# Style-modulated convolutions and a routed FFN on eight cores: new hand order of the early ScalarE and VectorE steps, new searched order behind it, last pair's FFN split 292/512/256

## Chip, cores and metric

One Trainium2 chip, eight NeuronCores, each with its own eighth of the batch and no exchange between cores. The time is the device time in microseconds of the slowest core. The time of the kernel before is the median of three runs, and its profile is one further execution, read on its slowest core.

## What is computed

The input x is 64 batches of 64 channels by 1024 positions, float32. Four layers of one-dimensional convolution with three taps follow each other, their weights scaled per batch by a style vector and normalised; the second doubles the length and blurs, the fourth blurs and halves it:

```
for i, typ in enumerate(('same', 'upsample', 'same', 'downsample')):
    s = style @ mod_w[i].T + mod_b[i]
    weight = SCALE * w[i] * s[:, None, :, None]
    weight = weight * rsqrt(sum(weight * weight, axis=(2, 3)) + EPS)
    out = conv(typ, out, weight) + b[i]            # with the blur for up and down
logits = y @ gate_w.T + expert_bias                # y = out, 64*64 rows of 1024
one_hot = one_hot(argmax(logits))
ffn = y @ W_up.T + (y @ lora_A[e].T) @ lora_B[e].T   # e the row's own expert, rank 8
out = x + ffn
```

## The kernel before, in words

A core has eight batches, worked as four pairs: two batches of 64 channels fill the 128 partitions of a tile. The names carry (i, a): pair i from 0 to 3, batch a of the pair, 0 or 1.

The four convolutions are folded. The first makes H (`first_h` for pair 0, `conv_h` for pair 1, `conv_h_middle` and `conv_h_outer` for pairs 2 and 3) from the style-scaled input XS. The weights of the other three are multiplied into one: a table T (from the fourth layer's blurred weights) gives Q (`first_q`, `make_q`) and Q gives R (`first_r`, `make_r`). Then `first_y` or `conv_y` makes the output Y of the four layers from H and R. `turn_y` transposes Y on TensorE and `yt_out` puts it into YT, the stationary operand of the FFN. For pairs 1 to 3 everything is float32 split into two fp32r parts, HI and LO, and each product is three passes: HI·HI, HI·LO, LO·HI. ScalarE makes the HI part (`split_x`, `scale_t`, `q_split`, `h_split`, `r_split`, `yt_out`, `ffn_hi`), VectorE the LO part by subtraction, in a step of the same name (`ffn_lo` for the FFN's weights WT). Pair 0 uses plain float32 products in the convolutions.

Before pair 0 stands a chain of small steps. `modulate` makes the styles, `square_w`, `sum_w` and `copy_sums` the weights' sums of squares, `demod` multiplies the two, `variances` and `root` and `invert_root` make 1/sqrt, `scales_e3` and `scales_e1_e2` the factors E1 to E3. T0, the first T, waits for E3 and `fill_t_table`; that copies the blurred weights V3R, made by `seed_v3` on ScalarE and `blur_v3` on VectorE. The second layer's blurred weights V1T (`seed_v1`, `blur_v1`) fill the table of R (`fill_r_table`, twice), for which `first_r` waits. Convolutions of the sequence ends go their own small way, `edge_h`, `edge_u`, `edge_v`, `edge_y`, TensorE and VectorE in turn.

The FFN of a pair has 1060 output columns: 4 gate columns, 32 columns of the low-rank factor A and 1024 columns of W_up. They lie in three regions with a PSUM bank each (f0B, f1B, f2B): 292, 384 and 384 columns (REG, L77). `ffn(j, r, first, end)` issues matmuls first to end-1 of the 24 of pair j, region r (8 chunks of the contraction, 3 passes each). After region 0 is complete, `route(j)` picks the expert on VectorE in seven small steps, `turn_z` and `z_out` transpose the picked coefficients, `low_rank(j, r)` adds the low-rank product to each region, and `add(j, r)` adds x and writes rows, which are stored by DMA. Pairs 0 to 2 are stored in one transfer, the last pair in two: what regions 0 and 1 hold when both are added, and region 2 at the very end.

Each engine runs a hand-written list of such steps, in its own order (ScalarE L586 to L683, VectorE L1007 to L1131, TensorE L1360 to L1452); semaphores tie them together. There is no scheduler. SP issues the DMAs in one order with waits between them: part 2, half 1 of the FFN's weights goes only when two of the four `ffn_lo(0, ·)` are done (it reuses their staging memory), the low-rank B and then pair 2's x (`load_x(2)`) when all four are done.

Of the kernel before, what the change touches and what calls it, by code (L numbers as in the profile page):

```python
# [9 lines left out]
ALU = mybir.AluOpType  # L10
# [3 lines left out]
P = 128  # L14
# [6 lines left out]
def adaln_ffn_kernel(  # L21
# [55 lines left out]
    REG = [(0, GA + 2 * P), (GA + 2 * P, 3 * P), (GA + 5 * P, 3 * P)]  # L77

# [8 lines left out]
    with ctx:  # L87
# [206 lines left out]

        def ffn_part(part, r, c0, c1):
            n0, n = REG[r]
            return WT[:, part, c0:c1, n0:n0 + n]
# [11 lines left out]
        def _(sp):  # L309
# [36 lines left out]
            cut = REG[2][0] - GA  # L346
# [40 lines left out]
        def _(act):  # L387
# [201 lines left out]
            seed_v1()  # L589
# [15 lines left out]
            h_columns(0, 0)
            scale_t(1, 1)
            r_from_psum(0, 0)
            ffn_hi(0, 1)
            fill_y_table()
            h_from_psum(0, 1)  # L610
            r_from_psum(0, 1)
            h_columns(0, 1)
            ffn_hi(1, 0)
            split_x(1, 0)
            y_first(0)
            split_x(1, 1)
            q_split(1, 0)
            q_split(1, 1)
            yt_out(0, 0)
            y_first(1)  # L620
            ffn_hi(1, 1)
            yt_out(0, 1)
            ffn_hi(2, 0)
            scale_t(2, 0)
            ffn_hi(2, 1)
            h_from_psum(1, 0)
            r_from_psum(1, 0)
            h_from_psum(1, 1)
            h_columns(1, 0)
            r_from_psum(1, 1)  # L630
            h_split(1, 0)
            h_columns(1, 1)
            r_split(1, 0)
            h_split(1, 1)
            scale_t(2, 1)
            split_x(2, 0)
            y_from_psum(1, 0)
            r_split(1, 1)
            h_middle(2, 0)
            scale_t(3, 0)  # L640
            split_x(2, 1)
            scale_t(3, 1)
            q_split(2, 0)
            yt_out(1, 0)
            y_from_psum(1, 1)
            q_split(2, 1)
            lora_hi()
# [9 lines left out]
            q_split(3, 0)  # L657
            h_columns(2, 1)
            q_split(3, 1)
            h_split(2, 1)  # L660
            y_from_psum(2, 0)
            r_split(2, 1)
            yt_out(2, 0)
            split_x(3, 1)
            r_from_psum(3, 0)
            y_from_psum(2, 1)
            h_middle(3, 0)
            z_out(1)
            r_split(3, 0)
            h_columns(3, 0)  # L670
            yt_out(2, 1)
            h_middle(3, 1)
            h_split(3, 0)
            h_columns(3, 1)
            r_from_psum(3, 1)
            y_from_psum(3, 0)
            h_split(3, 1)
            r_split(3, 1)
# [7 lines left out]
        def _(dve):  # L686
# [144 lines left out]
            def add(j, r):  # L831
# [5 lines left out]
                n0, n = REG[r]  # L837
# [175 lines left out]
            blur_v1()  # L1013
            sum_w()
            sum_s()
            square_s()
            scale_s23()
            variances()
            blur_v3()
            invert_root()  # L1020
            scales_e3()
            scales_e1_e2()
            first_t()
            edge_h_scale()
            blur_v1n()
            q_table_lo()
            first_q()
            scale_t(1, 0)
            edge_biases()
            edge_u()  # L1030
            r_odd_from_psum(0, 0)
            scale_t(1, 1)
# [3 lines left out]
            r_table_lo()  # L1036
            r_odd_from_psum(0, 1)
            ffn_lo(0, 4)
            ffn_lo(0, 6)
            edge_y()  # L1040
            ffn_lo(1, 0)
            split_x(1, 0)
            ffn_lo(1, 2)
            q_split(1, 0)
            yt_out(0, 0)
            q_split(1, 1)
            split_x(1, 1)
            x_differences(2, 0)
            ffn_lo(1, 4)
            yt_out(0, 1)  # L1050
# [3 lines left out]
            r_odd_from_psum(1, 0)  # L1054
            x_differences(2, 1)
            scale_t(2, 0)
            h_differences(1, 0)
            r_sums(1, 0)
            r_odd_from_psum(1, 1)
            h_differences(1, 1)  # L1060
            r_sums(1, 1)
            h_split(1, 0)
            r_split(1, 0)
            split_x(2, 0)
            ffn_lo(1, 6)
            scale_t(2, 1)
            h_split(1, 1)
            y_from_psum(1, 0)
            r_split(1, 1)
            route(0)  # L1070
            split_x(2, 1)
            yt_out(1, 0)
            ffn_lo(2, 6)
            y_from_psum(1, 1)
            lora_lo()
            q_split(2, 0)
            q_split(2, 1)
# [12 lines left out]
            h_from_psum(2, 1)  # L1090
            h_split(2, 0)
            r_split(2, 0)
            r_sums(2, 1)
            q_split(3, 0)
            h_differences(2, 1)
            split_x(3, 0)
            q_split(3, 1)
            h_split(2, 1)
            y_from_psum(2, 0)
            x_differences(3, 1)  # L1100
            r_split(2, 1)
            route(1)
            yt_out(2, 0)
            r_odd_from_psum(3, 0)
            split_x(3, 1)
# [420 lines left out]
```

## Time and profile before

| what | value |
|---|---|
| median of three runs | 113.01 us (112.91 to 113.42) |
| profiled execution, its own time | 113.38 us |
| its span, first to last instruction, slowest core | 111.6 us |
| spans of the eight cores | 110.2 to 111.6 us |
| TensorE busy | 106.7 us, 96% |
| VectorE, ScalarE busy | 81.3 us (73%), 60.6 us (54%) |
| share of TensorE in the chain that ended last | 86% |
| granted TensorE clock | full in all but one core (0.997) |

The chain that ended last is the one view to hold on to: it walks back from the last instruction, at each step to what released it. Where nearly all of it is TensorE, the time is TensorE's work plus its waits, and the ends. A piece there goes from the end of the piece before it to its own end; the timeline shows an instruction's own start and length, in which matmuls overlap.

### The profile page before, as it was taken

Reading aid. Unit: us, or ns where it says so; the run is one execution under the profiler, and the core shown is the slowest. Engines: PE = TensorE matmul, PEld = TensorE weight load, DVE = VectorE, ACT = ScalarE, POOL = GpSimd, SP = SyncE. Lnnn points to the kernel's source line nnn. Section 1 sums busy time; section 2 is a strip of 40 time slices with the busy share of each in tenths; the row PEclk is TensorE's granted clock in tenths of the full one; section 3 lists DMA queues with packets and bytes.
Section 4 is the critical chain, followed back from the end, with each engine's and each line's share of the span. In section 5 each row is a group of like instructions: output and inputs, shape, how many; then the busy total and the mean of one; then the engine's idle time right before and its main releaser. Section 6 shows DMA issues by size and latency. Waiting matters only on the chain.

```text
span 111.6 us, 1968 instructions; the slowest of 8 cores (110.2 to 111.6 us)
## 1 busy us (share of the span) xinstructions
PE 106.7 (96%) x715; PEld 101.9 (91%) x715; DVE 81.3 (73%) x190; ACT 60.6 (54%) x113; POOL 3.7 (3%) x26
## 2 busy tenths in 40 slices
PE   6997999999999999999999999999999999999990
PEld 6876789998998999999999999999999999999980
DVE  3138899979769999999999995998997803512301
ACT  5149897989699494689248635596526130200000
POOL 5001000002000000000000000000000000000000
PEclk9999999999999999999999999999999999999999
DMA  3799999978600000280047000000007500084021
GB/s 84 109 267 285 296 308 315 328 189 261 206 9 6 0 0 0 28 349 0 6 151 210 15 0 6 0 0 0 3 0 214 157 10 0 0 225 151 18 106 70
DMA packets 4185, 12.23 MB, mean 110 GB/s; under 512 B 432, under 2 KB 1072, under 8 KB 4176
## 3 DMA queue, kind: packets, MB, share of 16 engines
q1 hardware_dynamic: 4176, 12.10, 36.2%
q8 instruction: 6, 0.10, 0.4%
q14 instruction: 3, 0.02, 0.1%
HBM read 10.00 MB, written 2.10 MB: 108 GB/s over the span
## 4 chain that ended last, share of the span: by engine, by line
PE 86%; DMA 5%; DVE 4%; SPq 1%; issue 1%; DVEq 0%
PE f2B L1339 15%; PE f1B L1339 15%; PE f0B L1339 12%; PE yB L1312 8%; DMA wT<-conv_in 5%; PE qrB L1298 5%; PE tB L1325 3%; PE f1B L1236 3%; PE yB L1236 3%; PE qrB L1286 3%; PE h1B L1312 2%; PE h0B L1312 2%; PE h1B L1207 2%; PE h1B L1273 1%; PE h0B L1273 1%; PE h1B L1257 1%
## 5 line engine op out<-in xcount | busy, mean ns | idle before, releaser
L1339 PE MATMUL f2B<-WT,YT 128*128 128x384 f32 x96 | 18.3, 340 | 0.0
L1339 PE MATMUL f1B<-WT,YT 128*128 128x384 f32 x96 | 17.9, 338 | 0.0
L1339 PEld LDWEIGHTS f1B<-WT,YT 128*128 128x128 f32 x96 | 16.5, 188 | 0.1
L1339 PEld LDWEIGHTS f2B<-WT,YT 128*128 128x128 f32 x96 | 16.4, 188 | 0.1
L1339 PE MATMUL f0B<-WT,YT 128*128 128x292 f32 x96 | 14.0, 298 | 0.0
L1339 PEld LDWEIGHTS f0B<-WT,YT 128*128 128x128 f32 x96 | 13.1, 188 | 0.4 <-issue 0.2
L1312 PE MATMUL yB<-G,RR 128*128 128x256 f32 x72 | 9.6, 282 | 0.0
L1312 PEld LDWEIGHTS yB<-G,RR 128*128 128x128 f32 x72 | 9.0, 189 | 0.0
L491 ACT ACTIVATE YT<-tB 128x512 fp32r<-128x512 f32 x8 | 4.7, 592 | 7.6 <-PE tB L1325 7.6
L789 DVE SCALAR_TENSOR_TENSOR Y<-yB,d_all,mid 128x510 f32<-128x510 f32 x6 | 4.5, 749 | 5.2 <-PE yB L1312 5.2
L450 ACT ACTIVATE G<-H 128x771 fp32r<-128x771 f32 x6 | 5.1, 850 | 3.9 <-DVE H L753 3.9
L795 DVE TENSOR_TENSOR YT<-tB,YT 128x512 fp32r<-128x512 f32 x8 | 5.5, 685 | 2.4 <-ACT YT L491 2.4
L800 DVE TENSOR_TENSOR WT<-stage,WT 128x584 fp32r<-128x584 f32 (+1 forms) x8 | 6.6, 856 | 0.0
L1140 PE MATMUL f2B<-warm 128*128 128x128 f32 x22 | 5.4, 436 | 1.1 <-DVE warm L702 1.1
L496 ACT ACTIVATE zT<-tB 96x128 fp32r<-96x128 f32 x4 | 1.1, 272 | 9.7 <-PE tB L1346 9.5
L1298 PE MATMUL qrB<-Q,stat 128*128 128x256 f32 x45 | 6.1, 287 | 0.0
L1140 PEld LDWEIGHTS f2B<-warm 128*128 128x128 f32 x22 | 4.8, 329 | 1.1 <-DVE warm L702 1.1
L758 DVE TENSOR_TENSOR G<-H,G 128x771 fp32r<-128x771 f32 x6 | 5.7, 953 | 0.0
L782 DVE TENSOR_TENSOR RR<-R,RR 128x768 fp32r<-128x768 f32 x6 | 5.7, 951 | 0.0
L1298 PEld LDWEIGHTS qrB<-Q,stat 128*128 128x128 f32 x45 | 5.5, 189 | 0.1
L403 ACT ACTIVATE XS<-X,s 128x768 fp32r<-128x768 f32 x4 | 3.7, 929 | 3.2 <-DVE X L721 3.2
L501 ACT ACTIVATE WT<-stage 128x1168 fp32r<-128x1168 f32 (+1 forms) x4 | 5.3, 1331 | 0.0
(189 smaller groups left out, 200.7 us busy)
## 6 DMA issues: line engine op xcount, KB each, us to landing
rows<-x SPq DMA_DIRECT2D x4, 512.0 KB, 5.0
X<-x_pairs SPq DMA_DIRECT2D x3, 514.0 KB, 6.9
rows<-ffn_w SPq DMA_DIRECT2D x2, 768.0 KB, 13.9
stage<-ffn_w SPq DMA_DIRECT2D x2, 768.0 KB, 11.1
out<-rows SPq DMA_DIRECT2D x3, 512.0 KB, 3.7
stage<-ffn_w SPq DMA_DIRECT2D x2, 584.0 KB, 9.2
X<-x_first SPq DMA_DIRECT2D x2, 257.0 KB, 5.9
stage<-lora_b SPq DMA_DIRECT2D x1, 384.0 KB, 6.0
```

The costliest lines, as they stand in the source:

```text
L450: nc.scalar.activation(G[:, a, HI, :, 0:N + 1], h_planes(a), ACT.Copy).then_inc(h_hi, 1)
L491: nc.scalar.activation(YT[:, i % 2, HI, :, C * a:C * a + C], tB[:, :].rearrange("p (c o) -> p c o", o=C), ACT.Copy).then_inc(yt_hi, 1)
L501: nc.scalar.activation(ffn_part(HI, r, c0, c1), ffn_raw(r, c0, c1), ACT.Copy).then_inc(wt_hi, 1)
L758: nc.vector.tensor_tensor(G[:, a, LO, :, 0:N + 1], h_planes(a), G[:, a, HI, :, 0:N + 1].bitcast(F32), ALU.subtract).then_inc(h_lo, 1)
L782: nc.vector.tensor_tensor(RR[:, a, LO, :], R32[:, a, :], RR[:, a, HI, :].bitcast(F32), ALU.subtract).then_inc(r_lo, 1)
L795: nc.vector.tensor_tensor(yt[:, LO, :, :], tB[:, :].rearrange("p (c o) -> p c o", o=C), yt[:, HI, :, :].bitcast(F32), ALU.subtract).then_i ...
L800: nc.vector.tensor_tensor(ffn_part(LO, r, c0, c0 + 2), ffn_raw(r, c0, c0 + 2), ffn_part(HI, r, c0, c0 + 2).bitcast(F32), ALU.subtract).the ...
L1140: pe.matmul(bank[:, 0:P], warm[:], warm[:], start=True, stop=True)
L1236: mm = pe.matmul(y0B[a][:, N * f:N * f + N], R32[:, a, P * (3 - t):P * (4 - t)], h, start=(t == 0), stop=(t == 3))
L1298: mm = pe.matmul(dst[:, :, C * r:C * r + 2 * C], stat[:, w, R_TAB + t, :], Q[:, :, m, :].rearrange("p a (j f c) -> p f a j c", f=2, c=C)[: ...
L1312: mm = pe.matmul(dst, RR[:, a, w, P * taps[t]:P * taps[t] + P], G[:, a, m, g, t:t + N], start=(n == 0 and t == 0), stop=(n == 2 and t == 1))
L1339: mm = pe.matmul(fB[r][:, 0:n], YT[:, j % 2, w, c, :], WT[:, m, c, n0:n0 + n], start=(k == 0), stop=(k == FP - 1))
```

## The change

TensorE, ScalarE and VectorE issue the same steps in another order, from about 8 us on. `blur_v1` of VectorE (two linked instructions) is cut into `blur_v1_outer` and `blur_v1_inner`, which can stand apart. For the last pair alone the FFN's regions are 292, 512 and 256 columns, and the two stores of that pair are cut at column 768, not at 640.

```
+    REG_LAST = [(0, GA + 2 * P), (GA + 2 * P, 4 * P), (GA + 6 * P, 2 * P)]
...
+        def region(j, r):
+            return REG_LAST[r] if j == PAIRS - 1 else REG[r]
...
-            cut = REG[2][0] - GA
+            cut = region(PAIRS - 1, 2)[0] - GA
...
-            def blur_v1():
+            def blur_v1_outer():
                 dve.wait_ge(v1_seed, 1)
-                blur(V1T, w1, 2 * BLUR[1], P).then_inc(v1_ready, 1)
+                nc.vector.scalar_tensor_tensor(V1T[:, 2:5, :], w1, 2 * BLUR[1], V1T[:, 2:5, :], ALU.mult, ALU.add).then_inc(v1_step, 1)
+
+            def blur_v1_inner():
+                dve.wait_ge(v1_step, 1)
+                nc.vector.scalar_tensor_tensor(V1T[:, 1:4, :], w1, 2 * BLUR[1], V1T[:, 1:4, :], ALU.mult, ALU.add).then_inc(v1_ready, 1)
...
             def ffn(j, r, first_product, end):
...
-                n0, n = REG[r]
+                n0, n = region(j, r)
```

The same replacement of `REG[r]` by `region(j, r)` stands in `low_rank` and in VectorE's `add`. Of the three lists of steps two lines:

```
             y_from_psum(1, 0)
             h_split(1, 1)
-            y_from_psum(1, 0)
             r_split(1, 1)
```

**TensorE, from `demod` to the first `first_y`.** f0B<-s_sq,w_sum is `demod`, h1B<-X is `first_h(1, ·)`, tB<-xs_edge `edge_h`, T and Q `first_q` and `first_r`, tB<-h_edge `edge_u`, tB<-u_edge `edge_v`. Before:

```order
L1163 MATMUL f0B<-s_sq,w_sum 128x2x8 x2
L1207 MATMUL h1B<-X,h_tab 128x256 x4
L1171 MATMUL tB<-xs_edge,edge_in 128x80 x3
L1215 MATMUL qrB<-T,hq_tab 128x192 x2
L1215 MATMUL f0B<-T,hq_tab 128x192 x2
L1179 MATMUL tB<-h_edge,V1n 128x64 x3
L1223 MATMUL qrB<-Q,r_tab 128x128 x5
L1223 MATMUL f0B<-Q,r_tab 128x128 x5
L1188 MATMUL tB<-u_edge,v_tab 128x72 x3
L1236 MATMUL yB<-H,R 128x256 x4
```

And now:

```order
L1216 MATMUL h1B<-X,h_tab 128x256 x2
L1172 MATMUL f0B<-s_sq,w_sum 128x2x8 x2
L1216 MATMUL h1B<-X,h_tab 128x256 x2
L1180 MATMUL tB<-xs_edge,edge_in 128x80 x3
L1224 MATMUL qrB<-T,hq_tab 128x192 x2
L1224 MATMUL f0B<-T,hq_tab 128x192 x2
L1232 MATMUL qrB<-Q,r_tab 128x128 x5
L1232 MATMUL f0B<-Q,r_tab 128x128 x5
L1188 MATMUL tB<-h_edge,V1n 128x64 x3
L1245 MATMUL yB<-H,R 128x256 x4
L1295 MATMUL qrB<-TT,stat 128x2x192 x6
L1197 MATMUL tB<-u_edge,v_tab 128x72 x3
```

Half of `first_h(1, ·)` moved ahead of `demod`; `edge_u` moved behind `first_r`, and `edge_v` behind `make_q(1)`.

**ScalarE, the same stretch.** V1T and V3R feed the tables r_tab and t_const; T<-t_const is T0, Q<-qrB is Q0, stat<-r_tab is `r_table_hi`, WT<-stage `ffn_hi`. Before:

```order
L506 ACTIVATE r_tab<-V1T 64x384
L578 ACTIVATE stat<-hq_tab 128x256
L393 ACTIVATE V1n<-edge_in 64x384
L542 ACTIVATE rt_tmp<-var 128x32
L506 ACTIVATE r_tab<-V1T 64x384
L546 ACTIVATE t_const<-V3R 64x192
L547 ACTIVATE t_const<-V3R 64x192
L552 ACTIVATE T<-t_const,E 128x192
L582 ACTIVATE stat<-r_tab 128x640
L429 ACTIVATE H<-h0B,b0d 128x2x256
L411 ACTIVATE TT<-t_const,E 128x192
L557 ACTIVATE Q<-qrB,E 128x256
```

And now:

```order
L546 ACTIVATE rt_tmp<-var 128x32
L550 ACTIVATE t_const<-V3R 64x192
L551 ACTIVATE t_const<-V3R 64x192
L556 ACTIVATE T<-t_const,E 128x192
L510 ACTIVATE r_tab<-V1T 64x384
L561 ACTIVATE Q<-qrB,E 128x256
L510 ACTIVATE r_tab<-V1T 64x384
L433 ACTIVATE H<-h0B,b0d 128x2x256
L397 ACTIVATE V1n<-edge_in 64x384
L441 ACTIVATE H<-h_col 128x2
L415 ACTIVATE TT<-t_const,E 128x192
```

Both copies into r_tab moved behind T0, the second behind Q0 as well; `r_table_hi` left this stretch.

**VectorE, pair 1.** G<-H is `h_split`, RR<-R `r_split`, XS<-X `split_x`, WT `ffn_lo`, TT `scale_t`, Y<-yB `y_from_psum`, YT<-tB `yt_out`. Before:

```order
L758 TENSOR_TENSOR G<-H,G 128x3x257
L782 TENSOR_TENSOR RR<-R,RR 128x768
L713 SCALAR_TENSOR_TENSOR XS<-X,s,XS 128x768
L800 TENSOR_TENSOR WT<-rows,WT 128x2x384
L743 SCALAR_TENSOR_TENSOR TT<-t_const,E,TT 128x192
L758 TENSOR_TENSOR G<-H,G 128x3x257
L789 SCALAR_TENSOR_TENSOR Y<-yB,d_all,mid 128x510
L782 TENSOR_TENSOR RR<-R,RR 128x768
```

And now:

```order
L762 TENSOR_TENSOR G<-H,G 128x3x257
L757 TENSOR_TENSOR H<-H 128x2x257
L747 SCALAR_TENSOR_TENSOR TT<-t_const,E,TT 128x192
L717 SCALAR_TENSOR_TENSOR XS<-X,s,XS 128x768
L781 TENSOR_TENSOR R<-R 128x256
L793 SCALAR_TENSOR_TENSOR Y<-yB,d_all,mid 128x510
L762 TENSOR_TENSOR G<-H,G 128x3x257
L786 TENSOR_TENSOR RR<-R,RR 128x768
```

The second `h_split` of pair 1 moved from ahead of `y_from_psum(1, 0)` to behind it. What follows up to `q_split(2, 1)` are the same steps before and now (`r_split(1, 1)`, the seven of `route(0)`, `split_x(2, 1)`, `yt_out(1, 0)`, `ffn_lo(2, 6)`, `lora_lo`, `y_from_psum(1, 1)`, `q_split(2, 0)`), in another order.

## Rows read from the trace of the kernel before

**Rows 1.** The page: busy time of the engines, clock in 40 slices

```profile
PE 106.7 (96%) x715; PEld 101.9 (91%) x715; DVE 81.3 (73%) x190; ACT 60.6 (54%) x113; POOL 3.7 (3%) x26
...
PEclk9999999999999999999999999999999999999999
```

**Rows 2.** The chain that ended last, early: start, length (us), what

```profile
10.46 0.62 PE f0B L1163 x4
11.08 1.82 PE h1B L1207 x8
12.90 0.84 PE tB L1171 x6
...
15.45 0.88 PE tB L1179 x6
16.33 1.31 PE qrB L1223 x10
...
33.80 1.07 PE f0B L1339 x6
34.87 3.25 PE f2B L1339 x18
```

**Rows 3.** The timeline of PE at demod; in brackets idle time before, and releaser

```profile
10.46 0.62 PE L1163 MATMUL f0B<-s_sq,w_sum 128*128 128x16 f32 x4 [0.60 <-DVE s_sq L899]
```

**Rows 4.** The timeline of ACT: second copy into r_tab, T0, Q0

```profile
11.59 0.52 ACT L506 ACTIVATE r_tab<-V1T 64x384 f32<-64x384 f32 x1
...
13.20 0.45 ACT L552 ACTIVATE T<-t_const,E 128x192 f32<-128x192 f32 x1 [0.33 <-DVE E L945]
...
15.10 0.46 ACT L557 ACTIVATE Q<-qrB,E 128x256 f32<-128x256 f32 x1
```

**Rows 5.** The timeline of DVE: last part of blur_v1, first of invert_root

```profile
9.06 0.36 DVE L921 SCALAR_TENSOR_TENSOR V1T<-wT,V1T 128x192 f32<-128x192 f32 x1
...
11.88 0.34 DVE L938 RECIPROCAL d_all<-rt_tmp 128x32 f32<-128x32 f32 x1
```

**Rows 6.** The timeline of DVE before the first FFN: x_differences(2,0), yt_out(0,1), r_odd_from_psum(1,0)

```profile
31.58 0.69 DVE L721 TENSOR_TENSOR X<-X 128x512 f32<-128x512 f32 x1 [1.63 <-DMA X<-x_pairs]
...
33.06 0.68 DVE L795 TENSOR_TENSOR YT<-tB,YT 128x512 fp32r<-128x512 f32 x1
...
36.38 0.42 DVE L769 TENSOR_SCALAR R<-qrB,E 64x192 f32<-64x192 f32 x1
```

**Rows 7.** The chain that ended last, later: conv_y(1,0), make_r(2), FFN regions

```profile
44.35 1.44 PE yB L1312 x12
...
54.68 1.87 PE qrB L1298 x15
...
78.99 3.24 PE f0B L1339 x24
...
96.36 3.38 PE f0B L1339 x24
...
104.33 4.17 PE f2B L1339 x24
```

**Rows 8.** DVE: h_split(1,1); then a window, y_from_psum(1,0) to q_split(2,1): length, busy

```profile
45.08 0.96 DVE L758 TENSOR_TENSOR G<-H,G 128x771 fp32r<-128x771 f32 x1
...
46.06:54.37 8.31, 8.31 (x64) 8.15 (x63) 8.02 (x17) 6.15 (x12) 0.37 (x2) 1.00 0.40 128
```

**Rows 9.** The timeline of DVE at the end: add(3,0) and add(3,2)

```profile
104.19 0.42 DVE L839 TENSOR_TENSOR rows<-f0B,rows 128x256 f32<-128x256 f32 x1 [2.87 <-PE f0B L1356]
...
108.71 0.56 DVE L839 TENSOR_TENSOR rows<-f2B,rows 128x384 f32<-128x384 f32 x1 [3.63 <-PE f2B L1356]
```

**Rows 10.** DMA issues: KB each, median us from issue to landing

```profile
X<-x_pairs SPq DMA_DIRECT2D x3, 514.0 KB, 6.9
...
out<-rows SPq DMA_DIRECT2D x1, 320.0 KB, 2.2
...
out<-rows SPq DMA_DIRECT2D x1, 192.0 KB, 1.9
```

More of the change, by code:

```diff
@@ L610, in _ @@
[L610 to L616, printed above, removed]
+            fill_r_table(0)
+            first_q()
+            fill_r_table(1)
+            h_from_psum(0, 0)
+            seed_v1n()
+            h_columns(0, 0)
+            scale_t(1, 0)
+            r_from_psum(0, 0)
+            scale_t(1, 1)
+            ffn_hi(0, 0)
+            split_x(1, 0)
+            h_from_psum(0, 1)
@@ L637, in _ @@
-            y_from_psum(1, 0)
             r_split(1, 1)
             h_middle(2, 0)
+            yt_out(1, 0)
+            lora_hi()
+            y_from_psum(1, 1)
+            q_split(2, 0)
             scale_t(3, 0)
[L641 to L645, printed above, removed]
             q_split(2, 1)
-            lora_hi()
             h_middle(2, 1)
@@ L657, in _ @@
             q_split(3, 0)
+            q_split(3, 1)
+            r_split(2, 1)
+            split_x(3, 0)
             h_columns(2, 1)
-            q_split(3, 1)
+            y_from_psum(2, 0)
             h_split(2, 1)
-            y_from_psum(2, 0)
-            r_split(2, 1)
+            h_middle(3, 0)
             yt_out(2, 0)
+            y_from_psum(2, 1)
+            z_out(1)
             split_x(3, 1)
             r_from_psum(3, 0)
-            y_from_psum(2, 1)
-            h_middle(3, 0)
-            z_out(1)
+            h_middle(3, 1)
+            yt_out(2, 1)
+            r_from_psum(3, 1)
+            h_columns(3, 0)
+            h_split(3, 0)
             r_split(3, 0)
[L670 to L673, printed above, removed]
             h_columns(3, 1)
-            r_from_psum(3, 1)
+            r_split(3, 1)
+            h_split(3, 1)
             y_from_psum(3, 0)
-            h_split(3, 1)
-            r_split(3, 1)
             yt_out(3, 0)
@@ L1012, in _ @@
             square_w()
-            blur_v1()
             sum_w()
@@ L1035, in _ @@
             ffn_lo(0, 2)
-            r_table_lo()
             r_odd_from_psum(0, 1)
+            edge_y()
             ffn_lo(0, 4)
             ffn_lo(0, 6)
-            edge_y()
             ffn_lo(1, 0)
-            split_x(1, 0)
+            r_table_lo()
+            q_split(1, 0)
+            q_split(1, 1)
             ffn_lo(1, 2)
-            q_split(1, 0)
+            ffn_lo(1, 4)
             yt_out(0, 0)
-            q_split(1, 1)
             split_x(1, 1)
+            r_odd_from_psum(1, 0)
+            yt_out(0, 1)
             x_differences(2, 0)
-            ffn_lo(1, 4)
-            yt_out(0, 1)
             ffn_lo(2, 0)
@@ L1104, in _ @@
             r_odd_from_psum(3, 0)
-            split_x(3, 1)
-            r_sums(3, 0)
+            x_differences(3, 1)
             y_from_psum(2, 1)
             h_from_psum(3, 0)
+            split_x(3, 1)
             add(1, 0)
+            r_sums(3, 0)
+            yt_out(2, 1)
+            add(1, 1)
+            add(1, 2)
+            h_from_psum(3, 1)
             h_differences(3, 0)
-            yt_out(2, 1)
+            r_odd_from_psum(3, 1)
             r_split(3, 0)
-            h_from_psum(3, 1)
-            add(1, 1)
             h_split(3, 0)
-            r_odd_from_psum(3, 1)
+            r_sums(3, 1)
             h_differences(3, 1)
-            add(1, 2)
-            r_sums(3, 1)
+            r_split(3, 1)
             y_from_psum(3, 0)
             h_split(3, 1)
-            r_split(3, 1)
+            route(2)
             yt_out(3, 0)
-            route(2)
             y_from_psum(3, 1)
@@ L1369, in _ @@
             first_q(1)
-            edge_u()
             first_r(0)
             first_r(1)
-            edge_v()
+            edge_u()
             first_y(0, 0)
             make_q(1)
+            edge_v()
             first_y(0, 1)
             edge_y()
+            conv_h(1, 0)
             first_y(1, 0)
@@ L1412, in _ @@
             low_rank(0, 2)
+            turn_y(1, 1)
             make_r(2)
@@ L1437, in _ @@
             ffn(2, 0, 0, 12)
-            ffn(2, 0, 12, 24)
-            conv_y(3, 0)
             ffn(2, 2, 0, 8)
-            turn_y(3, 0)
             ffn(2, 2, 8, 12)
```

143 lines of the change are left out of this document (71 added, 72 removed).

## The prediction

> **What bounds the kernel.** I read the page first: TensorE (PE) is busy 106.7 of 111.6 us, at the full clock in all 40 slices [rows 1]. The chain that ended last says the same: from 10.46 us on it is PE almost without a break until 108.7, one piece starting where the last ended [rows 2, 7]. So the time is PE's work, which the change leaves as it is in number of matmuls, plus the few places where PE waits, plus the end behind the last matmul. I looked for these three in turn. A wait is seen in two ways: an idle time in brackets (0.60 us ahead of `demod` [rows 3]), or a piece that is longer than the same matmuls elsewhere. At the start of the first FFN six matmuls of 292 columns take 1.07 us [rows 2], where 24 take 3.24, 0.135 each [rows 7]: 0.81 would do, so 0.26 is waiting. The 18 of 384 columns behind them take 3.25, where 24 take 4.17, 0.174 each [rows 2, 7]: 3.13 would do, 0.12 more. Beyond that there is little to win in PE's queue, and what VectorE (DVE) and ScalarE (ACT) save counts only where PE waits for them.
>
> **Up to 16.4 us.** `blur_v1` leaves the path ahead of `demod`. Its two instructions (0.36 us the second [rows 5], the first the same) and ACT's seed of V1T no longer stand ahead of `sum_w`, so DVE's style squares, which end the 0.60 us wait, come about 0.7 us earlier, near 9.75. PE isn't there yet: half of `first_h(1, ·)`, half of 1.82 us [rows 2], now stands ahead of `demod`. PE ran out of work 0.60 us before 10.46, at 9.86 with the last matmul's drain, 9.65 by its queue; it goes on to 10.55 and issues `demod` then, 0.1 later than now. The other half and `edge_h` end at 12.9, where they end at 13.74 now [rows 2], so PE is 0.85 ahead. But it can't use this. T0 waits for the chain of the variances. `demod` is 0.1 later in it; `blur_v3` (two of 0.36) no longer stands between `variances` and `invert_root`, only one piece of `blur_v1` does, and I get the reciprocal at 11.7 against 11.88 [rows 5], T0 0.18 earlier than its 13.20 [rows 4]. PE waits for it from 12.9 to 13.6, where `first_q` starts. Next is ACT, which has moved both copies into r_tab behind T0: T0 at 13.03 to 13.48, the first copy (0.52 [rows 4]) to 14.15, Q0 when `first_q(0)` has drained at 14.5, 0.46 long [rows 4], the second copy to about 15.4. `first_r` needs both copies and starts near 15.45; the piece starts at 16.33 now [rows 2]. It is 0.88 earlier, but `edge_u`, which is done by then now, has moved behind it, and `edge_u` is a piece of 0.88 just ahead of it [rows 2]. So PE stands where it stood: **0.0**. The two waits have moved and kept their size.
>
> **16.4 us to the first FFN.** I followed each step of pair 0 by the durations of today's timeline. Most waits of PE are met with room: `edge_u`'s and `edge_v`'s inputs, `first_y`, `make_q(1)`, `make_r(1)`. DVE has no spare time from about 25 to 34, as the 1.63 us in which it waited for pair 2's x [rows 6] are now filled with `ffn_lo` moved forward. The last step, `yt_out(0, 1)`, ended at 33.74 [rows 6] and the FFN piece starts at 33.80 [rows 2]. In the new order I find it ending between 33.7 and 33.9, with `r_odd_from_psum(1, 0)`, two of 0.42 [rows 6], ahead of it. **0.0**, bounds -0.5 (PE's 0.6 us wait [rows 3] is won after all) and +0.5.
>
> **The first FFN.** Now 12 matmuls of region 0, not 6, stand ahead of region 2, so DVE has 0.8 us more to make region 2's LO weights. Both waits found above, 0.26 and 0.12, are covered: **-0.38**. `conv_y(1, 0)` then ends 0.38 before today's 45.79 (44.35 + 1.44 [rows 7]), at 45.41.
>
> **Pair 1 on DVE.** Here something is given back. Today `h_split(1, 1)`, 0.96 us, runs at 45.08 [rows 8], ahead of `y_from_psum(1, 0)`, while PE is still in `conv_y(1, 0)`: DVE is at work when it would otherwise wait. From `y_from_psum(1, 0)` at 46.06 to the end of `q_split(2, 1)` DVE's queue is 8.31 us with 8.02 busy [rows 8], and 0.31 behind that the piece of `make_r(2)` starts, at 54.68 [rows 7], which waits for both `q_split`. In the new order DVE idles up to 45.41, starts `y_from_psum(1, 0)` at 45.45 and has the same work and `h_split(1, 1)` before it: 45.45 + 8.31 + 0.96 + 0.31 = 55.03 against 54.68. So PE, which had gained 0.38, is now late by 0.35: a term of **+0.73**. `lora_lo` and `route(0)`, moved ahead of `y_from_psum(1, 1)`, make `turn_y(1, 1)` late too, but it ends before the same `make_r(2)` and costs nothing more. Bounds: 0 (the queue is shorter than read) and +0.96.
>
> **Pairs 2 and 3.** In the new order I find 0.4 us or more of room at each wait of PE behind 55 us, and none of today's waits to win: **0**. `x_differences` and pair 3's x come earlier, since all `ffn_lo` of region 1 are done some 6 us earlier.
>
> **Last pair's regions.** 24 matmuls go from 384 to 512 columns and 24 from 384 to 256. The 256-column price is 1.44/12 = 0.120 us, the 384-column one 0.174 [rows 7]. At 2.4 GHz, the level of the granted clock here [rows 1], 384 columns are 0.160 us, so a matmul costs 0.014 above its columns, 0.013 at 256. For 512 there is no row. From below it is 0.213, its columns alone; from above 0.232, 0.174 in proportion. I take 0.227, a constant 0.014 on top, since both rows show the same. 24 x (0.227 + 0.120 - 0.348) = **-0.02**, bounds -0.36 and +0.10. The Trainium skill (TensorE: Matmul & The Clock Gate, "Back-to-back issue gap") gives N/2.4 + 2.5 ns for a warm matmul; its own price for 512 columns, 0.216, would make this term -0.29 beside the row's 0.120, an estimate.
>
> **The end.** The last `add` goes from 384 columns, 0.56 us, to 256, 0.42 [rows 9]: -0.14. The last store goes from 192 to 128 KB; 192 KB landed in 1.9 us and 320 KB in 2.2 [rows 10], 0.15 for 64 KB: -0.15. The larger first store, issued near 105, is over before the last. **-0.29**.
>
> **Sum.** 0 + 0 - 0.38 + 0.73 + 0 - 0.02 - 0.29 = +0.04 us on the profiled execution's 113.38 us. That execution is 0.37 above the median of the runs, 113.01; against the median the forecast is 113.0 (113.05).
>
> **Rivals.**
> *The early order wins its wait.* If `first_r` doesn't wait for the second r_tab copy as I have it (ACT a few tenths faster, DVE's blur earlier), the 0.60 us of [rows 3] are gained in full: -0.56 in all, 112.4. For it: the step ahead of `demod` does get 0.7 us faster. Against it: three hand-overs, each at the edge. 0.20.
> *DVE's queue of pair 1 doesn't bind.* The -0.38 stays and +0.73 is only what is over PE's own arrival; if it is 0, the sum is -0.69, 112.3. For it: my DVE starts come from one trace. Against it: 8.02 of 8.31 busy. 0.12.
> *Wide matmuls are cheaper.* A mechanism of the last pair alone: a 512-column matmul streams with little on top, near its 0.213. -0.36 instead of -0.02: 112.7. The page named above points this way, and the rows at 256 and 384 columns, 0.013 and 0.014 on top, speak against it. 0.10.
> *Slower: DVE is late at the first FFN.* `yt_out(0, 1)` now waits behind `r_odd_from_psum(1, 0)` (0.84) and all the `ffn_lo` moved forward. If `split_x(1, 1)` starts on DVE later than about 31.8, `conv_h(1, 1)`, the FFN and all behind them shift by as much; with the 0.6 us I can't exclude, 113.65. Pair 2's x can add to it: `load_x(2)`, which waits for all four `ffn_lo(0, ·)`, is by my chain of DVE's steps issued near 27.2 and, at 6.9 us [rows 10], lands at 34.1, just where `x_differences(2, 0)` wants it; later than 34.5 it holds back the LO weights of region 2, and PE with them. 0.18.
> *The forecast itself,* 0.40, between 112.6 and 113.4.
>
> **How the numbers follow.** About 0.57 us, 0.5%, is what a measurement of this kernel can tell from no change. Faster than 112.45: most of the first two rivals, and both together (111.8): 0.27. Slower than 113.6: over half of the slow rival and the edge of the forecast: 0.16. The rest, 0.57, is within. The range runs from the second rival, 112.2, to 113.8, the slow rival with a tenth or two more; about 1 in 10 is left out at either side.
>
> **What would show it.** In the new profile: PE waits ahead of `first_q` (about 0.7) and `first_r` (0.3 to 0.4), and none ahead of `demod`; the first FFN piece at 33.8; `conv_y(1, 0)` done near 45.4, with DVE idle ahead of `y_from_psum(1, 0)` by half a microsecond or more; `make_r(2)` near 55.0 and ended last by `q_split`; 24 matmuls of 512 columns in 5.4 to 5.5 us; the span's end 2.6 behind the last matmul instead of 2.9. It is wrong if the first FFN starts before 33.4 or after 34.3, or if `make_r(2)` starts at 54.5 or before.

## The result, and the profile after: 1.3% slower, outside the range

The changed kernel takes 114.80 us (median of four runs, 114.43 to 117.57) against 113.22 us of the kernel before beside it (four runs). The ratio is 1.0127, 95% interval 1.0074 to 1.0179. The forecast was 113.0 us, the range 112.2 to 113.8. The profiled execution took 114.71 us. Some executions are slower because a core or a die runs at a lower granted clock; ratios leave them out, and where a kernel below has no other, its distances on cores 0 to 3, which kept theirs, are used alone.

The page of the changed kernel, the lines that answer to [rows 1], the span ahead of them:

```profile
span 112.9 us, 1968 instructions; the slowest of 8 cores (111.3 to 112.9 us)
...
PE 107.0 (95%) x715; PEld 101.1 (90%) x715; DVE 81.6 (72%) x190; ACT 61.1 (54%) x113; POOL 3.5 (3%) x26
...
PEclk9999999999999999999999999999999999999999
```

The engines do the same work at the same full clock. So the loss must be waiting of TensorE, and the chain that ended last says where. Its pieces up to the first FFN (start, length, what), answering to [rows 2]:

```profile
9.85 0.86 PE h1B L1216 x4
10.71 0.37 PE f0B L1172 x4
...
12.98 0.46 ACT T L556
13.45 0.14 issue
13.59 0.90 PE qrB L1224 x4
...
15.07 0.53 ACT r_tab L510
15.60 0.14 issue
15.73 1.35 PE qrB L1232 x10
...
31.32 0.73 ACT XS L410
...
32.07 0.76 DVE XS L720
...
32.88 1.71 PE h1B L1282 x12
34.58 1.78 PE f0B L1348 x12
36.37 3.13 PE f2B L1348 x18
```

`demod` (f0B, L1172) follows `first_h`'s piece without a wait. Behind it other engines stand at three points, where the kernel before has PE pieces alone but for 13.73 to 15.45: ahead of `first_q` (T0), ahead of `first_r` (the second copy into r_tab, ACT's L510) and ahead of `conv_h(1, 1)` (`split_x` on ACT and DVE). The FFN's first piece starts at 34.58; 12 matmuls take 1.78 where 1.62 would do.

Later in the same chain, answering to [rows 7]:

```profile
49.33 0.61 ACT YT L495
...
49.96 0.69 DVE YT L799
50.65 0.93 DVE XS L717
...
53.07 1.21 DVE BT L809
54.31 0.75 DVE Y L793
55.06 0.79 DVE Q L752 x2
...
55.90 2.04 PE qrB L1307 x15
```

For 6.5 us the chain leaves PE: it runs through `yt_out(1, 0)` on ACT and then through VectorE's whole queue up to `q_split`, for which `make_r(2)` waits. In the kernel before no such stretch exists. The timeline of DVE there, answering to [rows 8]:

```profile
46.44 0.75 DVE L793 SCALAR_TENSOR_TENSOR Y<-yB,d_all,mid 128x510 f32<-128x510 f32 x1 [1.03 <-PE yB L1321]
...
49.96 0.69 DVE L799 TENSOR_TENSOR YT<-tB,YT 128x512 fp32r<-128x512 f32 x1 [0.17 <-ACT YT L495]
```

DVE idles 1.03 us ahead of `y_from_psum(1, 0)`, as forecast, and then has one `h_split` more to do.

All eight cores give the same account. The chain of each, in medians over the cores (us from the span's start; the last row is a length, taken core by core):

| | before | changed | difference |
|---|---|---|---|
| first FFN piece starts | 33.65 | 34.36 | +0.71 |
| conv_y(1,0) starts | 43.23 | 44.05 | +0.82 |
| make_r(2) starts | 54.28 | 55.70 | +1.42 |
| last matmul ends | 108.28 | 109.79 | +1.51 |
| span | 111.20 | 112.45 | +1.25 |
| behind the last matmul, length | 2.91 | 2.73 | -0.18 |

The end of the chain and the last timeline rows, answering to [rows 7, 9, 10]:

```profile
101.01 2.77 PE f1B L1348 x12
...
107.03 2.85 PE f2B L1348 x24
```

```profile
110.03 0.42 DVE L843 TENSOR_TENSOR rows<-f2B,rows 128x256 f32<-128x256 f32 x1 [2.18 <-PE f2B L1365]
```

```profile
out<-rows SPq DMA_DIRECT2D x1, 384.0 KB, 2.8
...
out<-rows SPq DMA_DIRECT2D x1, 128.0 KB, 2.1
```

Twelve matmuls of 512 columns take 2.77, 0.231 each, and 24 of 256 take 2.85, 0.119 each.

### The profile page after: what moved, and what is told of

It reads as the page before. It is cut to its first block, busy times and chain, and to the rows that moved or that the text cites. A ratio compares the mean times of both kernels' runs of the same rounds, so it can differ in the third digit from the quotient of the medians.

```text
span 112.9 us, 1968 instructions; the slowest of 8 cores (111.3 to 112.9 us)
## 1 busy us (share of the span) xinstructions
PE 107.0 (95%) x715; PEld 101.1 (90%) x715; DVE 81.6 (72%) x190; ACT 61.1 (54%) x113; POOL 3.5 (3%) x26
## 4 chain that ended last, share of the span: by engine, by line
PE 80%; DVE 7%; DMA 5%; ACT 2%; issue 2%; SPq 1%; ACTq 0%; DVEq 0%
PE f1B L1348 16%; PE f2B L1348 13%; PE f0B L1348 12%; PE yB L1321 6%; DMA X<-x_first 5%; PE qrB L1307 3%; PE yB L1245 3%; PE f1B L1245 3%; PE qrB L1295 3%; PE tB L1334 2%; PE h0B L1216 2%; PE h0B L1321 2%; PE h1B L1282 2%; PE h0B L1282 1%; PE h1B L1321 1%
## 5 line engine op out<-in xcount | busy, mean ns | idle before, releaser
L1348 PE MATMUL f1B<-WT,YT 128*128 128x384 f32 (+1 forms) x96 | 19.4, 352 | 0.0
L1348 PE MATMUL f2B<-WT,YT 128*128 128x384 f32 (+1 forms) x96 | 16.6, 323 | 0.0
L1348 PEld LDWEIGHTS f2B<-WT,YT 128*128 128x128 f32 x96 | 15.3, 188 | 0.0
L471 ACT ACTIVATE RR<-R 128x768 fp32r<-128x768 f32 x6 | 5.0, 839 | 3.6 <-DVE R L781 3.6
```

The costliest lines, as they stand in the source:

```text
L471: nc.scalar.activation(RR[:, a, HI, :], R32[:, a, :], ACT.Copy).then_inc(r_hi, 1)
L1348: mm = pe.matmul(fB[r][:, 0:n], YT[:, j % 2, w, c, :], WT[:, m, c, n0:n0 + n], start=(k == 0), stop=(k == FP - 1))
```

## The experiments

Distances between points of the timeline turned out to repeat within 0.03 us over cores and executions wherever the order of the steps sets them, while the landing of the first DMAs shifts a whole core: the first FFN of the changed kernel starts at 33.20 us on core 3 and at 34.49 on core 0. So each step is read as a distance on cores 0 to 3 (from an instruction's own start; those starts lie up to 0.16 us ahead of the chain's pieces), and whole-kernel times only where there are several of them. `conv_y(1,0)` counts from its first matmul.

| us, cores 0 to 3 | first_r to first FFN | first FFN to conv_y(1,0) | from there to make_r(2) |
|---|---|---|---|
| before | 17.38 to 17.48 | 9.46 to 9.69 | 11.04 |
| changed | 18.76 | 9.60 | 11.81 |
| early_only | 18.76 to 18.79 | 10.28 | 11.04 |
| late_only | 17.38 | 9.49 | 11.81 |
| regions_only | as before | 9.46 | 11.04 |
| pair1_split_back | 18.76 | 9.60 | 11.81 |
| yt_behind_route | 18.76 | 9.60 | 11.57 |
| pair1_both | 18.76 | 9.60 | 10.93 to 10.96 |
| tables_early | 18.79 | 9.60 | 11.81 |
| split_x_early | 18.63 | 9.60 | 11.81 |
| split_x_and_yt | 18.50 | 10.53 | 11.81 |
| r_odd_late | 18.49 | 9.98 | 11.88 |
| demod_first | 18.76 | 9.60 | 11.81 |
| all_three | 18.53 | 10.53 | 10.94 |
| all_four | 18.54 | 10.53 | 10.93 |
| all_five | 18.53 | 9.98 | 11.33 |
| early_old_rest_mended | 17.37 | 9.49 | 10.96 |

From `first_r` to the FFN the changed order has `edge_u` (0.88) inside, the one before has it ahead.

**1. The orders and the regions apart.** `early_only` takes the new lists up to `conv_h(1, 1)` and `yt_out(0, 1)` and goes on with the old ones, `late_only` the reverse, both with

```
-    REG_LAST = [(0, GA + 2 * P), (GA + 2 * P, 4 * P), (GA + 6 * P, 2 * P)]
+    REG_LAST = REG
```

and `regions_only` has all the old lists with the new REG_LAST.

> Only the steps up to the first FFN in the new order (TensorE up to conv_h(1,1), ScalarE and VectorE up to yt_out(0,1)); everything behind, and the regions, as before. Theory 'two places' (the early order costs 0.7 us, the order of pair 1's steps behind the first FFN 0.6 us, the regions nothing): +0.7 us, ratio 1.006; first FFN piece 0.7 later than in the kernel before by the median of the cores, from conv_y(1,0) to make_r(2) 11.0 us as before. Rival 'late order' (the whole loss comes from the order behind the first FFN, the early shift would have been caught up by waits there): ratio 1.000 to 1.002.

> Only the steps behind the first FFN's start in the new order, the early ones and the regions as before. Theory 'two places': +0.6 us, ratio 1.005, with 11.65 us from conv_y(1,0) to make_r(2) instead of 11.04. Rival 'early order' (all of the loss is early, and pair 1's longer distance only follows from the late start): ratio 1.000, distance 11.04.

> Only the last pair's regions 292, 512 and 256; all orders as before. Theory 'two places': within 0.1 us of before; 24 matmuls of 512 columns take 5.5 us where 24 of 384 took 4.2, 24 of 256 take 2.85 where it was 4.2; the last add is 0.14 shorter, and the last store lands no earlier. Rival 'the regions pay for a part' (wide matmuls cost more than their columns, or the small last store costs what the add gains): +0.2 to +0.4 us. My recorded sum had -0.3 us.

Measured against before: `early_only` 1.0155 (1.0119 to 1.0190), `late_only` 1.0057 (1.0031 to 1.0082), `regions_only` 0.9976 (0.9944 to 1.0008). `late_only` is as said, 11.81 where before has 11.04. The rival that all is early, or all late, is out. But `early_only` costs 1.7 us (1.3 to 2.2), as much as the whole change and over twice the 0.7 that I expected. The timeline of PE shows where the rest of it goes:

```profile
36.08 3.36 PE L1348 MATMUL f2B<-WT,YT 128*128 128x384 f32 x18 [0.49 <-DVE WT L804]
```

Its chain (core 0) leaves PE ahead of the FFN and comes back only for region 2:

```profile
33.78 0.69 DVE YT L799
34.47 0.60 DVE X L725
35.07 0.88 DVE WT L804
...
36.08 3.36 PE f2B L1348 x18
```

The new early order makes VectorE late; the FFN's opening that was before, six matmuls of region 0 and then region 2, gives it no time to make region 2's LO weights. With the new opening, which belongs to the later part, it is 9.60 instead of 10.28. (No run changes the opening alone: the later part also moves ACT's `ffn_hi(2, 1)` ahead of `scale_t(2, 0)`.) So the later part pays a debt of the new early order and not one of the old, with which it has 9.49 against 9.46.

**2. Pair 1.** My theory was that of the forecast: `h_split(1, 1)` was moved behind `y_from_psum(1, 0)`, and the 0.77 us (11.81 against 11.04) are its length less some idle time. `pair1_split_back` undoes that alone, on ACT and on DVE:

```
-            y_from_psum(1, 0)
             h_split(1, 1)
+            y_from_psum(1, 0)
```

> The changed kernel with h_split(1,1) back ahead of y_from_psum(1,0), on ScalarE and VectorE, nothing else. Theory 'two places', the queue of VectorE from y_from_psum(1,0) on: that queue is shorter by one split, 0.9 us, and TensorE gets back all that it waits for it: distance from conv_y(1,0) to make_r(2) 11.0 to 11.1 instead of 11.65, and 0.55 us less in the time than the changed kernel, ratio to before 1.008. Rival 'the order of lora_lo and route ahead of y_from_psum(1,1)' is what delays make_r(2): distance stays above 11.4.

Measured: 1.0127 (1.0093 to 1.0162) against before, the changed kernel's own ratio, and the distance stays 11.81. My theory fell. DVE (core 7) shows what took its place:

```profile
46.65 0.75 DVE L793 SCALAR_TENSOR_TENSOR Y<-yB,d_all,mid 128x510 f32<-128x510 f32 x1 [0.15 <-PE yB L1321]
...
50.17 0.69 DVE L799 TENSOR_TENSOR YT<-tB,YT 128x512 fp32r<-128x512 f32 x1 [1.03 <-ACT YT L495]
```

The idle 1.03 us is gone ahead of `y_from_psum(1, 0)` and stands, to the hundredth, ahead of `yt_out(1, 0)` three steps later, which waits for ACT behind `turn_y(1, 0)`. In the new order `split_x(2, 1)` and `route(0)` are queued behind it. So there are two waits in series. `yt_behind_route` mends the second alone, `pair1_both` both:

```
-            yt_out(1, 0)
             split_x(2, 1)
             route(0)
+            yt_out(1, 0)
```

> The changed kernel with VectorE's yt_out(1,0) behind route(0) instead of ahead of split_x(2,1), nothing else. pair1_split_back left the distance from conv_y(1,0) to make_r(2) at 11.65 us, and showed 1.03 us of waiting ahead of yt_out(1,0) where the changed kernel has 0.17. Theory 'two waits in one queue' (between y_from_psum(1,0) and make_r(2) VectorE must have no waiting and no h_split; the one hides the other): here only the 0.17 go, distance 11.45 to 11.5. Rival 'yt_out alone': distance 11.04 as in the kernel before.

> Both edits: h_split(1,1) ahead of y_from_psum(1,0) on ScalarE and VectorE, and VectorE's yt_out(1,0) behind route(0). Theory 'two waits in one queue': 0.88 + 0.17 us less queue, so make_r(2) no longer waits for VectorE by more than in the kernel before: distance 11.04, 0.6 us less than the changed kernel, about 1.008 to before. Rival 'lora_lo ahead of y_from_psum(1,1)': turn_y(1,1) waits for it and the distance stays at 11.3 or more.

Measured: 11.57 and 10.93 to 10.96. Alone they give 0 and 0.24 us, together 0.87, more than the 0.77 that was lost. In `pair1_both` (core 0) neither long wait is left, and its chain runs through PE alone from 32.30 to beyond `make_r(2)`, at 54.67:

```profile
45.86 0.75 DVE L793 SCALAR_TENSOR_TENSOR Y<-yB,d_all,mid 128x510 f32<-128x510 f32 x1 [0.16 <-PE yB L1321]
...
50.64 0.68 DVE L799 TENSOR_TENSOR YT<-tB,YT 128x512 fp32r<-128x512 f32 x1
```

**3. The early steps.** The changed kernel has 0.76 us more from `demod` to the FFN. By its pieces: `demod` to `first_q` 3.04 against 3.34, -0.30; `first_q` to `first_r` 2.15 against 2.46, of which 0.81 were `edge_u`, so +0.50; `first_r` to the FFN 18.76 against 17.38, of which 0.88 are `edge_u` now, +0.50. (`edge_u` is 0.81 by its starts and 0.88 as a piece; the 0.07 are, but for rounding, the difference to 0.76.) `tables_early` goes for the first +0.50: both copies into r_tab ahead of Q0, and `blur_v1`'s two halves around the variances:

```
             fill_t_table()
-            first_t()
             fill_r_table(0)
-            first_q()
+            first_t()
             fill_r_table(1)
+            first_q()
```

```
-            variances()
             blur_v1_outer()
+            variances()
+            blur_v1_inner()
             invert_root()
...
             first_t()
-            blur_v1_inner()
```

> The changed kernel with the second layer's blur ahead of invert_root (outer ahead of variances, inner behind them) and the copies into r_tab put back: the first ahead of T0, the second directly behind it, Q0 last. Theory 'the second copy into r_tab holds first_r': first_r starts when Q0 is there, 0.5 us earlier (timeline start about 15.2 where the changed kernel has 15.73 on core 0), and most of it, 0.3 to 0.5, arrives at the first FFN. Rival 'VectorE's queue from 24 to 34 us is the bound': first_r is earlier, the first FFN not by more than 0.1.

Measured: `first_q` to `first_r` 1.51 instead of 2.15, demod to the FFN 23.34 to 23.36 instead of 23.95 on cores 1 to 3. So the whole of it was the wait for the second copy, and on these cores T0 isn't late for having it ahead. On core 0 the chain comes from the landing of the convolution weights and runs through DVE's queue, with `blur_v1`'s two halves in it: there `first_q` comes 3.32 behind `demod`, and demod to the FFN is 23.62. The chain (core 1):

```profile
12.13 0.46 ACT T L556
12.59 0.14 issue
12.73 0.89 PE qrB L1224 x4
...
14.27 1.36 PE qrB L1232 x10
```

`split_x_early` goes for the second +0.50. The changed chain enters `conv_h(1, 1)` through ACT's and DVE's `split_x(1, 1)` (XS, L410 and L720 in the rows above), on ACT behind `y_first(1)`:

```
-            y_first(1)
             split_x(1, 1)
+            y_first(1)
```

```
-            ffn_lo(1, 4)
             yt_out(0, 0)
             split_x(1, 1)
+            ffn_lo(1, 4)
```

> The changed kernel with split_x(1,1) ahead of y_first(1) on ScalarE, into its 0.94 us of waiting, and on VectorE ffn_lo(1,4) behind split_x(1,1). Theory 'conv_h(1,1) waits for the chain y_psum, y_first(1), split_x(1,1)': conv_h(1,1) follows turn_y(0,1) at once; its piece of the chain shrinks from 1.77 to about 1.45, the first FFN comes 0.25 to 0.35 earlier. Rival 'yt_out(0,1) is the bound there': the wait moves to the first FFN, which comes less than 0.15 earlier.

Measured: the wait of `conv_h(1, 1)` is gone, but the FFN is only 0.13 earlier. The next in the row is DVE's queue (core 0):

```profile
31.82 0.42 DVE R L773
...
32.25 0.42 DVE R L774
...
32.71 0.70 DVE YT L799
...
33.45 1.88 PE f0B L1348 x12
```

That is the place which the slow rival named: `r_odd_from_psum(1, 0)` ahead of `yt_out(0, 1)`. `split_x_and_yt` adds to it the exchange of these two, and `r_odd_late` puts `r_odd_from_psum(1, 0)` behind `ffn_lo(2, 4)` instead.

> split_x_early, and r_odd_from_psum(1,0) behind yt_out(0,1) on VectorE. split_x_early took conv_h(1,1)'s wait away, but the first FFN came only 0.13 earlier, its chain now VectorE's queue that ends in r_odd_from_psum(1,0) and yt_out(0,1). Theory 'VectorE's queue, r_odd ahead of yt_out': another 0.25 to 0.4, from first_r to the first FFN 18.2 to 18.4 us (changed kernel 18.76, split_x_early 18.63). Rival 'ffn_lo pulled forward is what fills the queue': no change from 18.63, since yt_out(0,1) then waits for ScalarE's copy instead.

> The changed kernel with split_x_early's two moves, and r_odd_from_psum(1,0) behind ffn_lo(2,4) on VectorE, as in the kernel before. Theory 'its place ahead of the FFN's inputs costs the time': from first_r to the first FFN 18.5 us as in split_x_and_yt (changed kernel 18.76), and from there to conv_y(1,0) 9.5 us as in the kernel before, not 10.53 (changed kernel 9.60): 0.35 less than the changed kernel in all. Rival 'ScalarE's ffn_hi(2,0) bounds region 2's weights there': 9.9 or more, no gain.

Measured, `first_r` to the FFN: 18.50 and 18.49, 0.27 won of 0.50. The other 0.23 I haven't followed to a cause; no run wins it. But `split_x_and_yt` gives 0.93 back at once, 10.53 to `conv_y(1, 0)`: now `r_odd_from_psum` and `x_differences` stand ahead of the LO weights of region 2, and PE waits for these (core 0):

```profile
36.56 1.63 PE L1348 MATMUL f2B<-WT,YT 128*128 128x384 f32 x8 [0.70 <-DVE WT L804]
```

`r_odd_late` still gives back 0.38 there, where I expected 9.5. That is near the rival's 9.9, but for the most part not where the rival had it: on core 1 the FFN's last piece ends at 43.91 and `conv_y(1, 0)` starts at 44.03, when DVE's `h_split(1, 0)` (42.97 to 43.93) is done, and its first six matmuls take 0.95 instead of 0.71. The single times, 115.21 and 114.88 us, are no better than the changed kernel's 114.80.

The last of the early steps is `demod`, which the changed order puts between the halves of `first_h(1, ·)`. It starts 3.43 us behind the first matmul of `first_h` on cores 0 to 2 and 3.37 on core 3, without a wait in the chain shown first, so PE's own queue sets it. `demod_first` puts it ahead:

```
-            first_h(1, 0)
             demod()
+            first_h(1, 0)
```

> The changed kernel with TensorE's demod back ahead of first_h(1,0), nothing else. Theory 'demod stands behind TensorE's own queue': demod starts 2.5 us after the first first_h instead of 3.43, first_q 0.6 to 0.8 earlier, and as in tables_early nearly all of it arrives at the first FFN: 23.2 to 23.4 us from where demod started (first first_h + 3.43) instead of 23.95. Rival 'the half moved ahead filled a real gap': TensorE now is late with first_h(1,1) and edge_h, and the first FFN comes less than 0.2 earlier.

Measured: a single time, 114.0 us. `demod` starts 2.57 to 3.38 us behind the first matmul: on core 0 PE waits 0.64 for DVE, behind the landing of the weights, on the others it waits for nothing; `first_q` is 3.20 to 3.27 behind it instead of 3.04. In the chain (core 1) PE goes from `edge_h` to `first_q` without a wait, and only the second r_tab copy holds `first_r`:

```profile
12.03 0.82 PE tB L1180 x6
12.85 0.01 issue
12.86 0.90 PE qrB L1224 x4
...
14.35 0.53 ACT r_tab L510
...
15.01 1.02 PE qrB L1232 x7
```

From the landing of the convolution weights (`w_sq` starts) to the FFN it is 25.90, where the changed kernel has 26.10 to 26.69 and before 25.53 to 25.63. Counted as the expectation counts, from 3.43 behind the first matmul, it is 23.25 and 23.41 on cores 2 and 1, as expected, and 23.72 and 24.13 on cores 3 and 0, where these weights landed later behind that matmul.

**4. All mendings together.** `all_three` is `tables_early`, `split_x_and_yt` and `pair1_both` in one; `all_four` adds `demod_first`; `all_five` is `all_four` with `r_odd_late`'s place for `r_odd_from_psum(1, 0)`.

> The changed kernel with the repairs of tables_early, split_x_and_yt and pair1_both together, regions as changed. Theory 'each place adds': against the changed kernel -0.60 (r_tab copies), -0.4 (split_x and yt_out), -0.7 (pair 1), so 1.7 us less than it and 0.2 to 0.5 us less than the kernel before: ratio 0.996 to 0.998. Rival 'VectorE is simply full': the gains overlap, and the time is within 0.1 us of before or above.

> all_three with demod ahead of first_h(1,0) as well. Theory 'each place adds': another 0.5 to 0.7 us, ratio to before 0.990 to 0.993, the first FFN 0.7 us earlier than in the kernel before when both are counted from the landing of the convolution weights. Rival 'VectorE is full before the first FFN': no more than 0.2 us better than all_three.

> all_four with r_odd_from_psum(1,0) behind ffn_lo(2,4) on VectorE. Theory 'the causes add': 1.0 us less than all_four, so 0.7 to 0.9 us less than the kernel before, ratio 0.992 to 0.995, with from the first FFN to conv_y(1,0) 9.5 to 9.6 us and from there to make_r(2) 10.9 to 11.0. Rival 'something else is slower in the new order': ratio 0.999 or above though the stages are as said.

Measured: 1.0083 (1.0044 to 1.0122), 1.0027 (0.9994 to 1.0060) and 1.0035 (1.0016 to 1.0055). I expected 0.998 or less of each. Each mending holds where it stands in the table, but for pair 1's in `all_five` (11.33), and yet no sum beats the kernel before. With all of them it takes 25.49 to 25.83 us from the convolution weights to the FFN, where before takes 25.53 to 25.63: the new early order, once its waits are mended, is no earlier than the old one. In `all_five` 0.4 us are then lost up to `conv_y(1, 0)` (9.98), 0.3 up to `make_r(2)` (11.33), and all behind `make_r(2)` gives some 0.3 back: +0.4, as measured. I read it so: what is won on PE early is asked back from DVE later, because `ffn_lo` and `r_odd_from_psum` have to be somewhere in its queue. The two places of `r_odd_from_psum(1, 0)`, 10.53 and 9.98, bear this out; that no place is free isn't shown. Which order of `all_five`'s DVE steps would give the 9.46 and 10.93 at once I haven't tried.

**5. A version that beats both.** From this: the early order as before, the new regions, and the new later order with both mendings of pair 1. That is `early_old_rest_mended`. `regions_again` repeats `regions_only` beside it.

> The steps up to the first FFN as before, the rest in the new order with pair1_both's two moves, and the new regions. Theory 'the early order is what still costs' (in all_five it gives back as waits behind the first FFN what it gains ahead of it): first FFN as in the kernel before, 9.5 us to conv_y(1,0), 10.95 to make_r(2), the end 0.15 to 0.25 shorter: 0.3 to 0.4 us less than before, ratio 0.996 to 0.998. Rival 'the later order costs as well': ratio 1.000 or above.

> regions_only once more, beside the run above on the same chip. Theory 'the regions are worth the shorter end alone' (0.05 us more on TensorE, 0.1 to 0.25 less behind it): ratio 0.998 to 1.000. Rival 'they gain more': 0.996 or below.

Measured: 0.9971 (0.9952 to 0.9991), 112.91 us against 113.26, and 0.9989 (0.9963 to 1.0015). So it is 0.3% faster than before and some 1.5% faster than the changed one, by the two ratios. It has the lowest median here, but its interval overlaps that of the regions alone, which can't be told from no change in whole-kernel times; their rows can (below). The chain of `early_old_rest_mended` (core 4) is PE's:

```profile
32.91 1.81 PE f0B L1348 x12
34.72 0.10 issue
34.81 3.36 PE f2B L1348 x18
...
53.97 1.78 PE qrB L1307 x15
```

By medians over the cores, from the instructions' own starts, it wins 0.08 from `conv_y(1, 0)` to `make_r(2)`, 0.14 from there to the last pair (41.63 against 41.77) and 0.27 behind the last matmul (2.64 against 2.91), and loses 0.06 in the last pair's matmuls. The 0.14 is the new later order's own gain: from the end of `make_r(2)` to the last pair every run with the later order as changed has 39.60 to 39.62 on cores 0 to 3, and every run with it as before 39.72 to 39.76. Which of the steps wins it I haven't followed.

## Why the prediction was wrong

The forecast was +0.04 us on the profiled execution, the two executions lie 1.33 apart (114.71 and 113.38). Term by term, by the medians over the cores:

- **Up to 16.4 us, 0.0**, and **to the first FFN, 0.0 (-0.5 to +0.5)**: measured together +0.71. This is the step that failed. Up to `first_q` it came as followed: `demod` is held by PE's own queue, and `first_q` starts 3.04 behind it, where the forecast had 3.05. (That the times too agree, 13.59 on the changed kernel's slowest core and 13.6, is partly luck: that core's first matmul of `first_h` starts at 7.12, that of the core followed at 6.90.) But the two copies into r_tab and Q0 run in series with their hand-overs: the second copy ends at 15.60, not 15.4, with 0.14 of hand-over behind it, and `first_r` starts at 15.73, not 15.45: +0.28. PE stands idle for 0.61 there, not for 0.3 to 0.4. (Nor did the prediction name the one break in the early PE chain of the kernel before, DVE's edge steps and V1n from 13.76 to 15.41 ahead of `edge_u`.) `tables_early` shows that this wait is all from that order. And pair 0, which I had followed step by step on DVE to "between 33.7 and 33.9", was +0.50: `conv_h(1, 1)` waited for `split_x(1, 1)`, on ACT behind `y_first(1)`, and behind that the FFN for `yt_out(0, 1)`. The runs that mend both win 0.27; the cause of the other 0.23 stays open. I had looked at DVE's queue there and not closely enough at ACT's. The prediction's own sign of being wrong came with it: on the slowest core the first FFN starts at 34.58, after 34.3.
- **The slow rival** (0.18) named the place, `split_x(1, 1)` and `yt_out(0, 1)` behind `r_odd_from_psum(1, 0)`, and its size, 0.6. The first part came true, and `split_x_early` shows that the second stands right behind it. Pair 2's x, its other part, landed in time: DVE doesn't wait for it in the changed kernel. It priced this on top of an unchanged rest, 113.65; in truth the term below it failed as well.
- **The first FFN, -0.38**: measured +0.11 on the median of the cores (9.58 to 9.69, from the table's medians 43.23 - 33.65 and 44.05 - 34.36). The two waits of 0.26 and 0.12 were read on one core, on which pair 2's x had come late: DVE idles 1.63 us for it there [rows 6]. Over the eight cores this idle time is 1.38 to 1.63 on four and 0.24 to 0.91 on the other four; the latter four have the shortest distance, 9.46. Core 0:

```profile
30.15 0.69 DVE L721 TENSOR_TENSOR X<-X 128x512 f32<-128x512 f32 x1 [0.41 <-DMA X<-x_pairs]
```

  So on those cores there was next to nothing to win. And a late DVE takes 0.16 in the first 12 matmuls of the new order. In `early_only` the old opening costs 0.7 more than the new; against the old order it wins nothing.
- **Pair 1, +0.73**: measured +0.60 by the chain's pieces, +0.77 by the instructions' starts. The size was right and the mechanism only half, so that the size is in part luck. The forecast said that `lora_lo` and `route(0)`, moved ahead of `y_from_psum(1, 1)`, cost nothing more, and named `h_split(1, 1)`. But `route(0)` stood ahead of that step before the change too; what moved ahead of `route(0)` is `yt_out(1, 0)`, and the forecast passed it over; `pair1_split_back` shows that moving this back gains nothing as long as `yt_out(1, 0)` stands ahead of `split_x(2, 1)` and `route(0)`. I had taken the busy time of DVE's queue (8.02 of 8.31) for its bound; in it were steps with a release time of their own.
- **Pairs 2 and 3, 0**: +0.04 from `make_r(2)` to the last pair by the chain's pieces (41.67 to 41.72), which looks like the forecast and isn't quite. `make_r(2)`, on which PE had to wait, takes 2.04 as a piece, where it took 1.87 straight behind other matmuls; these 0.17 go with pair 1's wait and are why it is +0.77 by the starts. From the end of `make_r(2)` on, the new order wins 0.13 (39.61 against 39.74).
- **The last pair's regions, -0.02**: +0.05 (12.33 to 12.38 in `regions_only`). 2.77/12 = 0.231 per matmul of 512 columns, against 0.227 taken and 0.232 as the upper bound, and 2.85/24 = 0.119 for 256. The constant on top is 0.018 at 512, not 0.014. The rival of the cheap wide matmul is out. The Trainium skill (TensorE: Matmul & The Clock Gate, "Back-to-back issue gap"), which the forecast named, gives its 0.216 for an isolated matmul of 512 columns and about 0.131 for a sustained stream; the 0.231 of this kernel's stream agrees with neither.
- **The end, -0.29**: by the medians the last matmul ends 1.51 later and the span 1.25, -0.26, about as forecast; the `add` takes 0.42 and the store 2.1. But it isn't won on every core: core by core the changed kernel has 2.62 to 2.94, the kernel before 2.89 to 2.97, and on its slowest core, with 2.94, nothing is won.

Of these, +0.71 at the first FFN and the lost -0.38 (0.49 off) make 1.20 of the 1.21 that the span's median is over the forecast's +0.04; the rest cancels. The rival "the early order wins its wait" (0.20) is out; "DVE's queue of pair 1 doesn't bind" is out too.

## What to carry to other kernels

When steps are moved in hand-written queues, follow every engine that feeds the step, and for each step ask when it can start at the earliest, not only how long the queue is: two waits in series show as one, and mending either alone can give nothing. A wait read on one core may be that core's DMA; look at it on all the cores before it is a term. And a faster start is worth only what the engine behind it can keep up with: judge it by the distance to the point where all meet again.

## What the runs showed of the hardware

Distances between instructions repeat within 0.03 us on cores 0 to 3 and from kernel to kernel wherever the order sets them (18.76 from `first_r` to the FFN on all four in the changed kernel, the same again in `demod_first`), while `w_sq` starts between 6.61 and 8.38 us on these cores, with the landing of its weights. So a stage of 10 us can be compared to 0.3% of itself, 0.03 us, from one profile each, where five rounds of the whole kernel give an interval of 0.2 to 0.4% of 113 us, 0.2 us and more, to either side. And from ACT's T or r_tab to PE's matmuls on it the chain shows 0.14 us of "issue" each time, where it shows 0.02 from ACT to DVE at `yt_out(1, 0)` and 0.04 from DVE to PE behind `split_x(1, 1)`. The early chain ACT, PE, ACT, PE pays the 0.14 at each step into PE. It isn't a matter of the two engines alone: from DVE's WT to PE's matmuls of region 2 it is 0.14 as well (`early_only`, core 0, 35.95). What sets it no run here shows.
